# Last image with its outputs over three PSUM banks and its end shared by ScalarE and VectorE, taps loaded first, and other orders of the work

### What is the reference?

```python
x = x + conv(gn(x), w3, w5, w7)       # gn: 32 groups of 3 channels; depthwise 3x3, 5x5, 7x7, 32 channels each
x = x + wkv(gn(x), ...)

def wkv(x, Wk, Wv, Wr, Wo, ln_g, ln_b, w_decay, u):
    xs = transpose(x.reshape(B, C, H * W), (0, 2, 1))
    k, v, r = xs @ Wk.T, xs @ Wv.T, xs @ Wr.T
    real_w = -exp(w_decay)
    # in exact arithmetic, without the running maximum, for one direction:
    #   y[t] = (p + exp(u + k[t]) * v[t]) / (q + exp(u + k[t]))
    #   p = exp(real_w) * p + exp(k[t]) * v[t];  q = exp(real_w) * q + exp(k[t])
    x_fwd = wkv_scan(real_w, u, k, v)
    x_bwd = flip(wkv_scan(real_w, u, flip(k, 1), flip(v, 1)), 1)
    h = sigmoid(r) * 0.5 * (x_fwd + x_bwd)
    h = (h - mean(h)) * rsqrt(var(h) + eps) * ln_g + ln_b      # over the channels
    return transpose(h @ Wo.T, (0, 2, 1)).reshape(B, C, H, W)
```

### What was edited?

In the last image the output matmuls of chunk t go to bank t mod 3 of `o_ps`, `k_ps`, `v_ps`, and wait only for `finish` of chunk t - 3. For its chunks 4 to 6 there is no residual matmul; VectorE's new `finish` adds bias and residual and writes the store buffer. The quotients of its last two units, 12 and 13, are formed by VectorE's new `quotient`. SyncE issues the loads of the taps and the first constants ahead of the pixels of image 0. All five lists are in another order; below, the first and last lines of each list, the rest left out.

```diff
@@ -85,6 +85,7 @@
 
 RING = 3
 BUFS = 6
+TAIL_FINISH = 4
 HS = 2
 STORES = 2
 
...
 SP_ORDER = """
-    windows.1.2 to.0.0 windows.1.1 to.0.2 to.0.4 to.0.6 to.0.8 windows.1.0 to.0.10 pixels.2 windows.2.2 to.1.0-3
-    windows.2.1 to.1.4-6 windows.2.0 to.1.7-11 pixels.3 to.2.0 store.0.0 windows.3.2 to.2.1-3 store.0.1
...
+    to.0.0 windows.1.2 to.0.2 windows.1.1 to.0.4 windows.1.0 to.0.6 to.0.8 to.0.10 pixels.2 windows.2.2 to.1.0-2
+    windows.2.1 to.1.3 windows.2.0 to.1.4-11 pixels.3 to.2.0-1 store.0.0 windows.3.2 store.0.1 to.2.2 windows.3.1
...
 """
...
 ACT_ORDER = """
-    scale1.0 scales.0 windows.0.0-1 spread.0.0-2 high.0.0 spread.0.3 windows.0.2-6 high.0.1 windows.0.7-10
-    high.0.2 scale1.1 high.0.3 scales.1 decays.0 to.0.1 windows.0.11 windows.1.0 high.0.4 windows.1.1 to.0.3
-    high.0.5 windows.1.2-3 to.0.5 windows.1.4 to.0.7 high.1.0 to.0.9 to.0.11 windows.1.5 high.1.1 windows.1.6
...
-    finish.2.4 deviation.2.6 invert.3.5-6 gates.3 gate.3.0-4 finish.2.5 gate.3.5-6 logs.3 invert.3.7-10 square.3.0
-    finish.2.6 deviation.3.0 square.3.1 invert.3.11 square.3.2 deviation.3.1 finish.3.0 square.3.3 deviation.3.2
-    invert.3.12 finish.3.1 invert.3.13 square.3.4 deviation.3.3 finish.3.2 square.3.5 deviation.3.4 finish.3.3
-    square.3.6 deviation.3.5 finish.3.4 deviation.3.6 finish.3.5-6
+    scale1.0 spread.0.0-1 scales.0 windows.0.0-3 spread.0.2 high.0.0 spread.0.3 windows.0.4 high.0.1 windows.0.5-6
+    to.0.1 high.0.2 windows.0.7 scale1.1 decays.0 windows.0.8-11 high.0.3 scales.1 to.0.3 high.0.4 windows.1.0-1
+    high.0.5 windows.1.2-3 high.1.0 to.0.5 high.1.1 windows.1.4-5 to.0.7 to.0.9 windows.1.6 to.0.11 scale2.0
...
+    deviation.2.5 invert.3.3 finish.2.4 square.2.6 invert.3.4 deviation.2.6 invert.3.5 gates.3 gate.3.0-6 logs.3
+    invert.3.6-9 finish.2.5-6 square.3.0 invert.3.10 square.3.1 deviation.3.0 square.3.2 deviation.3.1 invert.3.11
+    deviation.3.2 finish.3.0 square.3.3 invert.3.12 deviation.3.3 finish.3.1 square.3.4 invert.3.13 finish.3.2
+    deviation.3.4 square.3.5 finish.3.3 square.3.6 deviation.3.5-6
 """
...
 POOL_ORDER = """
-    shift.0 mask.0.0 low.0.0 mask.0.1-3 low.0.1 mask.0.4 low.0.2 shift.1 low.0.3 mask.0.5 low.0.4 mask.1.0 low.0.5
-    low.1.0 mask.1.1 low.1.1 mask.1.2 weigh.0.0 low.1.2 weigh.0.1 mask.1.3 weigh.0.2-3 mask.1.4 weigh.0.4
...
-    gate.2.10 quotient.2.11 gate.2.11 quotient.2.12-13 quotient.3.0 gate.2.12 quotient.3.1 gate.2.13
-    quotient.3.2-13
+    shift.0 mask.0.0-1 low.0.0 mask.0.2 low.0.1-2 shift.1 mask.0.3 low.0.3 mask.0.4-5 low.0.4 mask.1.0 low.0.5
+    mask.1.1 low.1.0 mask.1.2 low.1.1 weigh.0.0 low.1.2 mask.1.3 weigh.0.1-4 mask.1.4 quotient.0.0 low.1.3
...
+    mask.3.5 gate.1.13 low.3.4-5 quotient.2.2-7 gate.2.7 quotient.2.8 gate.2.8 quotient.2.9-10 gate.2.9
+    quotient.2.11 gate.2.10-11 quotient.2.12-13 quotient.3.0 gate.2.12-13 quotient.3.1-11
 """
...
 PE_ORDER = """
-    mean1.0 negated.0 square1.0 scales.0 convolve.0.0-2 mean1.1 convolve.0.3-4 negated.1 convolve.0.5-7 square1.1
-    convolve.0.8 scales.1 convolve.0.9-15 transposes.0 parts.0.0-1 convolve.1.0 mean2.0 output.0 square2.0
-    convolve.1.1-2 bias.0 values.0.0 keys.0.0 convolve.1.3 values.0.1 keys.0.1 convolve.1.4 keys.0.2 values.0.2
...
-    residual.2.3 values.3.4 keys.3.5 project.2.3 keys.3.6 values.3.5 centre.2.5 residual.2.4 variance.2.5
-    values.3.6 centre.2.6 project.2.4 variance.2.6 receptance.3.0-1 residual.2.5 project.2.5 receptance.3.2-6
-    residual.2.6 project.2.6 centre.3.0-1 variance.3.0 residual.3.0 centre.3.2 variance.3.1 project.3.0 centre.3.3
-    variance.3.2 residual.3.1 variance.3.3 project.3.1 centre.3.4 residual.3.2 project.3.2 variance.3.4 centre.3.5
-    residual.3.3 project.3.3 variance.3.5 centre.3.6 residual.3.4 project.3.4 variance.3.6 residual.3.5
-    project.3.5 residual.3.6 project.3.6
+    mean1.0 negated.0 square1.0 scales.0 transposes.0 mean1.1 convolve.0.0-2 negated.1 convolve.0.3-4 square1.1
+    convolve.0.5-9 scales.1 convolve.0.10-15 convolve.1.0 parts.0.0-1 convolve.1.1 mean2.0 output.0 square2.0
+    convolve.1.2-3 bias.0 keys.0.0 values.0.0 convolve.1.4 values.0.1 keys.0.1 convolve.1.5 values.0.2 keys.0.2
...
+    variance.2.3 residual.2.2 project.2.2 keys.3.5 residual.2.3 centre.2.4 project.2.3 variance.2.4 values.3.5
+    keys.3.6 residual.2.4 centre.2.5 values.3.6 variance.2.5 project.2.4 centre.2.6 variance.2.6 receptance.3.0-1
+    residual.2.5 receptance.3.2-6 project.2.5 residual.2.6 project.2.6 centre.3.0-1 variance.3.0 centre.3.2
+    variance.3.1 residual.3.0 project.3.0 variance.3.2 residual.3.1 centre.3.3 residual.3.2 variance.3.3
+    project.3.1 centre.3.4 residual.3.3 project.3.2 variance.3.4 project.3.3 centre.3.5-6 project.3.4
+    variance.3.5-6 project.3.5-6
 """
...
 DVE_ORDER = """
-    stats1.0.0-2 negate1.0 means1.0 prepare.0.0-2 split.0.0-1 spread.0.0-3 stats1.1.0 high.0.4 spread.0.4 high.0.5
-    stats1.1.1 spread.0.5 stats1.1.2 spread.0.6 negate1.1 add.0.0 high.0.6-7 spread.0.7 means1.1 add.0.1
-    stats2.0.0 add.0.2 stats2.0.1 add.0.3 stats2.0.2-3 place.0.0 add.0.4 stats2.0.4 add.0.5 stats2.0.5 place.0.1
-    projections.0 aggregate.0 means2.0 norms2.0 output.0 weights2.0 bias.0 add.1.0 stats2.1.0 scan.0.0
...
-    weigh.3.1 sums.2.13 scaled.2.2 scan.3.1 weigh.3.2 scan.3.2 weigh.3.3 scaled.2.3 scan.3.3 sums.3.0-2 weigh.3.4
-    scaled.2.4 scan.3.4 weigh.3.5 scan.3.5 sums.3.3 scaled.2.5 sums.3.4 weigh.3.6 scan.3.6 sums.3.5-6 scan.3.7
-    scaled.2.6 scan.3.8-10 sums.3.7-9 scan.3.11 join.3.7 sums.3.10 join.3.8 scan.3.12 sums.3.11 join.3.9-10
-    scaled.3.0 scan.3.13 scaled.3.1 sums.3.12 join.3.11 sums.3.13 scaled.3.2 join.3.12 scaled.3.3 join.3.13
-    scaled.3.4-6
+    prepare.0.0-1 stats1.0.0-2 negate1.0 prepare.0.2 means1.0 split.0.0 spread.0.0-2 stats1.1.0 spread.0.3
+    stats1.1.1-2 split.0.1 spread.0.4 negate1.1 high.0.4 spread.0.5 high.0.5 means1.1 high.0.6 spread.0.6 add.0.0
+    spread.0.7 high.0.7 stats2.0.0 projections.0 add.0.1-2 stats2.0.1 add.0.3-4 stats2.0.2-4 place.0.0 add.0.5
+    stats2.0.5 place.0.1 aggregate.0 means2.0 norms2.0 output.0 weights2.0 add.1.0 stats2.1.0 bias.0 scan.0.0
...
+    scaled.2.1 weigh.3.1 sums.2.11-13 weigh.3.2 scan.3.1 scaled.2.2 weigh.3.3 scan.3.2-3 weigh.3.4 scaled.2.3
+    sums.3.0-2 scan.3.4 weigh.3.5 scaled.2.4 scan.3.5 sums.3.3-4 weigh.3.6 scaled.2.5 scan.3.6 sums.3.5 scan.3.7
+    sums.3.6 scaled.2.6 scan.3.8-9 sums.3.7 scan.3.10 sums.3.8-9 scan.3.11-12 join.3.7 sums.3.10 join.3.8-9
+    scan.3.13 scaled.3.0 sums.3.11 join.3.10 sums.3.12 scaled.3.1-2 join.3.11 quotient.3.12 sums.3.13 join.3.12
+    scaled.3.3 quotient.3.13 join.3.13 scaled.3.4 finish.3.4 scaled.3.5-6 finish.3.5-6
 """
...
@@ -419,6 +416,10 @@
 
             return (ln_ps, *conv_ps)[t % 3 if n.r == IMAGES - 1 else 0]
 
+        def out_bank(n, t):
+
+            return (o_ps, k_ps, v_ps)[t % 3 if n.r == IMAGES - 1 else 0]
+
         mean1_ps, var1_ps = small_ps[0:CG, 0:GROUPS], small_ps[0:CG, GROUPS:2 * GROUPS]
         negm1_ps, scales1_ps = small_ps[:, 2 * GROUPS:3 * GROUPS], small_ps[:, 3 * GROUPS:5 * GROUPS]
         small2 = small_ps[0:C, 64:160]
@@ -560,6 +561,10 @@
         def block_row(img, j):
             return ring[:, img.slot, :].rearrange("c (q i j) -> c q i j", q=PHASES, i=BI)[:, :, j, :]
 
+        def in_tail(n, t):
+
+            return n.r == IMAGES - 1 and t >= TAIL_FINISH
+
         def store_slot(n, t):
             return n.count(NCH, t) % STORES
 
@@ -644,9 +649,9 @@
                 for u in range(STORES):
                     sp.wait_ge(s_out[u], 16 * len(range(u, images * NCH, STORES)))
 
+            sp.dma_start(w32, w_taps).then_inc(s_wload, 16)
+            sp.dma_start(cst[:, 0:C_EARLY], consts[:, 0:C_EARLY]).then_inc(s_const, 16)
             load_pixels(Image(0))
-            sp.dma_start(cst[:, 0:C_EARLY], consts[:, 0:C_EARLY]).then_inc(s_const, 16)
-            sp.dma_start(w32, w_taps).then_inc(s_wload, 16)
             load_windows(Image(0), 2)
             sp.dma_start(msk[:, :], mask).then_inc(s_mask, 16)
             load_windows(Image(0), 1)
@@ -771,7 +776,7 @@
                 slot, used = store_slot(n, t), n.count(NCH, t) // STORES
                 act.wait_ge(s_o, n.count(NCH, t + 1))
                 wait(act, s_out[slot], 16 * used)
-                act.activation(res[:, slot, :], o_ps[0:C, 0:CH], ACT.Identity, bias=wob[:, 0:1]).then_inc(s_fin, 1)
+                act.activation(res[:, slot, :], out_bank(n, t)[0:C, 0:CH], ACT.Identity, bias=wob[:, 0:1]).then_inc(s_fin, 1)
 
             def gate_table(_):
                 act.preload_act_table_set("sigmoid_and_others")
@@ -1023,14 +1028,22 @@
 
             def residual(n, t):
                 pe.wait_ge(s_ring[n.slot], n.uses(RING, 16 * GROUPS))
-                wait(pe, s_fin, n.count(NCH, t))
-                pe.matmul(o_ps[0:C, 0:CH], cst[0:C, C_IDENT:C_IDENT + C], block_row(n, chunk_out(n, t)),
+                if n.r == IMAGES - 1:
+
```

(107 more changed lines are left out.)

33 lines of the change are left out of this document (15 added, 18 removed).

### Where does the old version spend its time?

One profiled execution on the slowest core, in us unless ns is written; L12 is line 12 of the kernel. 1 busy time (PEld: TensorE's weight loads), 2 busy tenths in 40 slices (PEclk: granted clock), 3 DMA queues, 4 the chain that ended last, 5 costly groups with the idle time before them and its releaser, 6 DMA issues. The chain is left out here.

```text
span 340.0 us, 5044 instructions; the slowest of 8 cores (332.4 to 340.0 us)
## 1 busy us (share of the span) xinstructions
...
## 2 busy tenths in 40 slices
PE   0259995999738799999799999998899997929992
...
DVE  2796460999999999999999999999947999999841
ACT  1391631586875577795878677578545777855871
POOL 0143630566386939795775786233549572242200
PEclk9999997999956999999999999999656997875997
...
## 3 DMA queue, kind: packets, MB, share of 16 engines
...
## 5 line engine op out<-in xcount | busy, mean ns | idle before, releaser
L1301 DVE TENSOR_TENSOR_SCAN states<-decay_ps,states,terms 96x448 f32<-96x448 f32 x96 | 104.1, 1125 | 0.6
L975 PE MATMUL conv_ps<-planes,wmat_hi 128*128 128x196 f16 x576 | 82.0, 256 | 8.4 <-ACT wmat_hi L673 6.9
L975 PE MATMUL conv_ps<-planes,wmat_lo 128*128 128x196 f16 x288 | 73.6, 255 | 0.0
L975 PEld LDWEIGHTS conv_ps<-planes,wmat_hi 128*128 128x128 f16 x576 | 54.4, 101 | 26.5 <-issue 17.8
L1311 DVE SCALAR_TENSOR_TENSOR states<-terms,eu,states 96x896 f32<-96x896 f32 x56 | 64.8, 1179 | 0.9
L859 POOL TENSOR_TENSOR states<-states 96x448 f32<-96x448 f32 x28 | 34.9, 1248 | 57.1 <-ACT states L747 57.1
L857 POOL TENSOR_TENSOR yfirst<-states 96x448 f32<-96x448 f32 x28 | 33.9, 1220 | 29.4 <-DVE states L1311 13.2
L981 PE MATMUL v_ps<-ring,wg 96*96 96x448 f32 x80 | 43.8, 631 | 4.2 <-DMA ring<-xpix 4.1
L981 PE MATMUL k_ps<-ring,wg 96*96 96x448 f32 x88 | 44.3, 586 | 2.8 <-DVE wg L1258 1.3
L745 ACT ACTIVATE states<-states 96x448 f32<-96x448 f32 x56 | 31.7, 566 | 17.6 <-DVE states L1311 17.6
L1016 PE MATMUL ln_ps<-th,cst 96*96 96x448 f32 x48 | 26.1, 628 | 11.0 <-DVE th L1322 6.4
...
## 6 DMA issues: line engine op xcount, KB each, us to landing
...
terms<-in_taps_dram SPq DMA_DIRECT2D x1, 576.0 KB, 8.7
```

The costliest lines, as they stand in the source:

```text
L975: last = pe.matmul(conv_ps[t % 2][:, side * PLANE:(side + 1) * PLANE], tap, view[:, bh:bh + BI, bw:bw + BJ], start=(at == 0), stop=(at == ...
L1301: dve.tensor_tensor_scan(state[:, buf(n, g), skip:size], aw.broadcast_to([C, size - skip]), pixels(term, n, g, 1, skip), first, ALU.mult, ...
```

### How long did it take before?

| | |
|---|---|
| time, median of 3 runs | 342.52 us (340.78 to 343.11) |
| the profiled execution's own time | 341.83 us |
| its span, slowest core | 340.0 us (cores 332.4 to 340.0) |
| granted TensorE clock, mean of a core | 0.908 to 0.933 |
| busy on the slowest core: PE, DVE, ACT, POOL | 83%, 85%, 64%, 51% |
| DVE scans (L1301), x96 and x16 | 104.1 us and 16.5 us |
| DVE sums (L1311), x56 | 64.8 us, 1179 ns each |
| POOL quotients of the second direction (L859), x28 | 34.9 us, 1248 ns each |
| PE residual (L1027) and output (L1032) matmuls, x56 each | 28.4 us and 28.0 us |

### What was predicted before the run?

The prediction took VectorE, busy nine tenths of nearly every slice, to fix the middle's length. With 2 to 3 us less at the end and about 1 us later at the start, net about 2 us less: 340.2 us, range 335.5 to 345.0.

### What happened to the run time?

Run time went down by 3.4%.

The changed kernel takes 331.62 us (median of 4 runs, 328.63 to 332.76) beside 342.81 us for the kernel before: ratio 0.9661, 95% interval 0.9572 to 0.9749. That is 11.2 us less. The profiled execution took 332.76 us, its span is 331.0 us. In some executions a part of the cores is granted a lower clock and the time is longer: the median times in this document count them, the ratios and their intervals leave them out.

A forecast was written before the change was run, and what follows sets the result against it.

The forecast's parts named there:

- 2 to 3 us gained at the end: Tail after the last join, 9.55 us before: an earlier last projection and fewer queued matmuls save 2 to 3 us.
- up to 1 us lost at the start: Loads of image 0: with taps ahead of pixels, first convolution about 1 us later, most of that passed on.
- the middle keeps its length: Between start and end: VectorE busy nine tenths of nearly every slice, so no change unless new orders open idle time.
- no wait for the copy of the chunk before: Last chunk's output: three banks and no residual matmul let the last projection start at 331.6, saving 1.5 us.
- no queued matmuls ahead of the last centring: Last centring matmul on TensorE: fewer queued matmuls ahead of it give up to another 1.4 us.
- The two quotients on VectorE: Last image's end: they save GpSimd's longer operation but cost VectorE about 0.62 us each, so about nothing.
- the pixels 2 us later behind the taps: Start, loads of image 0: with the taps ahead, pixels land 2 us later, and with them the scales.
- The rival named in the forecast: Tail at TensorE's lower clock and first convolution 3 us late: about 346 us; chance of slower 0.15.

### Why was the prediction wrong in size?

The forecast was 340.2 us, in a range of 335.5 to 345.0, with 2 to 3 us gained at the end and up to 1 us lost at the start. (From the 342.5 us of before these terms add up to 340.5 to 341.5 us, a little more than the 340.2 given.) The measured 331.62 us lies below the range: right in direction, 8.6 us off in size.

**The step that failed: the middle keeps its length.** The forecast put the time between start and end at no change, since VectorE is busy nine tenths of nearly every slice there and new orders could only open idle time. Busy was read as working. In fact the main cause of the measured 11.2 us lies there, in the new orders of the work between the start and the end: with the old end put back and only the new orders and loads kept, the kernel took 334.79 us, ratio 0.9787 (0.9727 to 0.9847), while the new end alone under the old orders took 342.19 us, ratio 0.9989 (0.9948 to 1.003). The last image's first scan starts 8.5 us earlier in the changed kernel.

**Most of it is VectorE held up by GpSimd.** Before, 17 or 18 VectorE instructions of a core took longer than their form by 11.4 us in all; after, 6 or 7 by 3.7 us. They start inside a GpSimd operation and last until it is over and most of their own work is done: a product over 16 columns took 1.08 us instead of 0.18, a sum 2.08 instead of 1.14. With GpSimd's operations cut to 32 columns, in an unchanged order with unchanged waits, the kernel before had 2.2 us of extra length left and its median core was 9.0 us shorter (time 335.80 us, ratio 0.9708). Between the first scan and the last it was 11.0 us shorter, of which 8.0 are extra length; the other 3.1 are idle, which the cut can have taken away by other ways too. The changed kernel under the same cut lost 2.1 us, and the gap between the two shrank from 11.6 to 3.4 us by the ratios. The new orders put those instructions, or GpSimd's, elsewhere.

It hits some forms only. Of the 448 sums of the eight cores (two inputs in SBUF) 41 started with more than 0.25 us of a GpSimd operation still to run; 38 were long by 0.16 to 0.95 us, and all 41 ended 0.95 us after that operation did. Of the 768 scans with one input in SBUF and the decay in PSUM 412 started so; the longest took 1.15 us, beside a median of 1.12. It works the other way round too: 138 GpSimd operations started with more than 0.25 us of a sum still to run, and all were long, by 10.9 us on each core. The Trainium skill's page "SBUF — State Buffer", section "Who interferes with whom", states this as a rule: a VectorE instruction with two SBUF inputs contends with a GpSimd instruction that reads SBUF, one with at most one outside the two-port modes does not, and the later one blocks fully. The trace agrees for sums and scans: 38 of 41 against 0 of 412. It differs a little on "fully": as a sum takes 1.14 us and ended 0.95 us after the GpSimd operation, about 0.19 us of it passed beside that operation. Two kinds of instruction with one tensor input in SBUF were long as well, the spreading of the taps (28 times on the eight cores) and the scaling of the projection weights (8 times); why was not looked into.

It was to be seen in the profile of before. The profile's page gives the sums 1179 ns each, and the source listing of that line a median of 1141 and a maximum of 2075:

```profile
L1311 DVE SCALAR_TENSOR_TENSOR states<-terms,eu,states x56: 1118/1141/2075, 67.5 to 319.0; 96x896 f32<-96x896 f32 x56
```

The gate products of the last image had a mean of 836 ns where the one that the forecast used, at 324.50, took 622; the one at 321.95 took 1.38 us.

**Less idle, with the clock in it.** The stretch from image 2's first scan to image 3's has 3.0 us of idle in the median core before and 0.8 after. On core 6 of before VectorE waits 2.9 us for the weights' scale of the last image's norm, whose matmuls run at the lower of TensorE's two levels, 1.2 GHz. The waits of VectorE and the windows on core 6, before (us, then busy of each engine, granted clock):

```profile
DVE wg L1258 <- ACT rsq L697: 2.9, 1, 2.9
```

```profile
236.00:240.00 4.00, 3.28 (x23) 1.96 (x21) 4.00 (x6) 3.52 (x5) 0.00 (x0) 1.00 0.63 103
240.00:250.00 10.00, 9.35 (x23) 4.66 (x24) 6.63 (x15) 3.90 (x9) 7.76 (x6) 0.52 0.08 22
250.00:260.00 10.00, 10.00 (x22) 4.71 (x22) 7.71 (x13) 5.60 (x10) 5.33 (x4) 0.50 0.06 17
```

Ahead of the fall TensorE had stood idle 1.26 us at 230.5 and 0.72 us at 239.2. Then a pair of output matmuls that took 0.92 us takes 1.70. The cores of this one execution make a comparison: four had the lower level for 16 to 17 us of this stretch and took 65.7 to 66.3 us with 4.8 to 5.4 us idle; the other four had it for 7 to 10 us and took 64.0 to 64.4 us with 1.0 to 1.2 us idle. So the longer low level goes with about 2 us; it fell on cores 0, 2, 3 and 6, the slowest two among them. After, all eight run this stretch at 2.4 GHz, in 61.4 us, with 0.8 us idle. That the new order of the norm's steps keeps the clock up was not tried apart from the rest, and two executions speak against it as the only reason: with GpSimd's operations cut and the old orders kept, six cores of eight stayed at 2.4 GHz in this stretch, and with the new orders and the old end one core had the low level for 15.6 us and took 64.2 us.

**The end: forecast 2 to 3 us, measured 1.2 in the traces and 0.8 to 3.2 in the times.** The forecast took the last output copy for the end of the work. The last write of the output came earlier relative to the last gating product by 2.3 us, 9.6 to 7.3 us, as forecast (no wait for the copy of the chunk before, no queued matmuls ahead of the last centring), and the new finish took 0.68 us where 0.7 were reckoned. But the kernel ends with a check of the bounds on VectorE, whose flag every engine reads, and on the slowest core the end of the span came 5.8 us after that flag before and 5.9 us after (on all cores of both 5.4 to 6.9 us, of which TensorE's branch on the flag takes 4.0 to 5.4). Before, VectorE had nothing to do after its last scaled product, and the check ran beside ScalarE's copy; now it starts after VectorE's own last finish. From the last gating product to the end only 0.5 us is left (14.7 to 14.2 us). Put ahead of the last finish, the check gave 1.1 us of it back on the median core. From the last image's first scan to the end the new end is worth 1.2 us, under the old orders and under the new ones. In the times it is 0.8 us under the old orders, and 3.2 us under the new ones (334.79 to 331.62), which the traces do not account for. The two quotients on VectorE were forecast as about nothing; they were not measured by themselves.

**The start: first convolution 1 us later and most of it passed on.** The forecast put the pixels 2 us later behind the taps and the first convolution 1 us later. The statistics of the last pixels start 2.9 us later (medians 8.5 and 11.4) and the first convolution 3.2 us later (20.9 and 24.1), but only 0.4 us reaches the first scan (60.2 and 60.6). In both kernels VectorE stands idle some 8 us there, before for the convolution of image 1, after for GpSimd's weighted values:

```profile
DVE xpix L1198 <- PE conv_ps L975: 8.1, 1, 8.1
```

```profile
DVE states L1309 <- POOL terms L851: 7.7, 1, 7.7
```

The rival named in the forecast, the tail at the lower clock and a first convolution 3 us late giving 346 us, came half true. The late start came, and cost next to nothing; TensorE was granted full speed from 310 us to 321 us on the slowest core, so the tail did not run at the lower clock.

**What stays open.** The orders were changed all at once, so which moves took the extra length away is not known. How much of the 4.8 us of idle that went is due to the clock, to GpSimd's results coming sooner or to the moves themselves is not known either, nor why the new end is worth more under the new orders. Executions of one kernel differ by some us (328.63 to 332.76 us for the changed one).
